# Source factors gathered in written-out code, and the first layer norm of the layer 1 edges moved to ScalarE and VectorE

**Trace summary.** How to read it: one execution, slowest core, us unless ns; L and a number is a source line. 1 busy time by engine, 2 the same in 40 slices (tenths; PEclk the granted TensorE clock), 3 DMA queues, 4 the chain that set the end, 5 groups by cost and what they waited for, 6 DMA issues and landing times. The chain is left out here.

```text
span 2995.1 us, 68851 instructions
## 1 busy us (share of the span) xinstructions
PE 2439.1 (81%) x14998; PEld 2030.7 (68%) x14998; DVE 2291.4 (77%) x9604; ACT 1788.1 (60%) x4904; POOL 2388.4 (80%) x2287
## 2 busy tenths in 40 slices
PE   2320888888886688888888579999999999999997
PEld 1110777767775477777777468888888888888886
DVE  7980455545553699999999469999999999999998
ACT  1210444444443344444444358888888888888888
POOL 6766677778886588888888478888888888888887
PEclk9999999999998799999999889999999999999999
DMA  5870678878886355554555466666666666666664
GB/s 210 352 314 4 156 190 196 199 185 202 200 200 164 70 86 83 84 85 82 86 84 84 42 180 219 217 221 218 219 216 218 216 221 220 218 217 217 218 218 162
DMA packets 401150, 521.96 MB, mean 174 GB/s; under 512 B 174667, under 2 KB 256849, under 8 KB 401105
## 3 DMA queue, kind: packets, MB, share of 16 engines
q1 hardware_dynamic: 317936, 453.21, 46.6%
q0 software_dynamic: 81536, 67.80, 16.8%
q10 hardware_dynamic: 1632, 0.46, 0.1%
HBM read 263.43 MB, written 257.40 MB: 174 GB/s over the span
## 5 line engine op out<-in xcount | busy, mean ns | idle before, releaser
L1364 PEld LDWEIGHTS pair<-n1w,n_x1T 128*128 128x128 f32 x2352 | 363.9, 191 | 72.5
L1364 PE MATMUL pair<-n1w,n_x1T 128*128 128x192 f32 (+2 forms) x2352 | 405.8, 322 | 0.0
L1422 ACT ACTIVATE n_x<-n_y,n_shift,n_rstd 128x160 f32<-128x160 f32 x784 | 344.0, 509 | 101.9 <-POOL n_shift L1313 101.8
L584 POOL DMA_INDIRECT d_agg<-total,rows x196 | 313.5, 1600 | 101.2 <-issue 47.7
L930 POOL DMA_INDIRECT d_agg<-g_total,g_rows x196 | 316.3, 1614 | 88.3 <-issue 68.7
L1364 PE MATMUL pair<-n0w,n_xT 128*128 128x160 f32 (+3 forms) x2352 | 367.6, 306 | 1.6 <-ACT n_xT L1413 1.6
L1311 POOL TENSOR_TENSOR n_rstd<-n_var,n_half 128x8 f32<-128x8 f32 (+1 forms) x199 | 323.9, 1628 | 40.0 <-DVE n_var L1463 37.8
L1431 ACT ACTIVATE n_res<-n_z,n_shift,n_rstd 128x160 f32<-128x160 f32 x784 | 346.5, 531 | 2.7 <-POOL n_shift L1313 2.7
L1364 PEld LDWEIGHTS pair<-n0w,n_xT 128*128 128x128 f32 x2352 | 330.1, 192 | 12.8 <-ACT n_xT L1413 2.4
L1326 POOL TENSOR_TENSOR n_b<-n_b,n_x 128x640 f32<-128x640 f32 x196 | 302.7, 1544 | 15.4
L1472 DVE SCALAR_TENSOR_TENSOR n_y<-pair,n_a,n_b 128x160 f32<-128x160 f32 x784 | 246.9, 378 | 72.7 <-PE pair L1364 67.0
(11 more groups left out here) (199 smaller groups left out, 6509.1 us busy)
## 6 DMA issues: line engine op xcount, KB each, us to landing
d_agg<-zero SPq DMA_DIRECT2D x196, 384.0 KB
n_s<-d_agg SPq DMA_DIRECT2D x196, 384.0 KB, 3.4
d_agg<-zero SPq DMA_DIRECT2D x98, 644.0 KB, 3.5
n_s<-d_agg SPq DMA_DIRECT2D x196, 322.0 KB, 3.3
n_x<-in_x SPq DMA_DIRECT2D x196, 320.0 KB, 3.0
out<-n_res SPq DMA_DIRECT2D x196, 320.0 KB, 2.2
d_ybase<-yb SPq DMA_DIRECT2D x98, 160.0 KB
g_yb<-d_ybase SPq DMA_DIRECT2D x98, 160.0 KB, 2.2
```

The costliest lines, as they stand in the source:

```text
L584: pool.indirect_dma_start(t["agg0"], at, total[:, q.h, j, :], None, compute_op=ALU.add).then_inc(s[f"sc{q.h}"], 16)
L1364: return pe.matmul(o[:, d, c0:c0 + width], xTs[:, chunk * P:chunk * P + P], w[:, at:at + width], start=start, stop=stop, skip_group_check= ...
L1422: ins = act.activation(x1[:, q.h3, j, :], y[:, q.h, j, :], ACT.Identity, bias=shift[:, q.h, J + j:J + j + 1], scale=rstd[:, q.h, J + j:J + ...
```

**Old kernel.**

| | before |
|---|---|
| time, median of 3 runs | 2989.03 us (2985.26 to 2999.97) |
| profiled execution, its time / its span | 2996.89 us / 2995.1 us |
| busy share of the span: PE, DVE, ACT, POOL | 81%, 77%, 60%, 80% |
| mean granted TensorE clock | 0.978 |
| 0 to 230 us (preparation, without its end): PE, DVE, ACT, POOL busy | 66.04, 189.16, 40.70, 158.96 us |
| VectorE's idle time at the start of the next stage (its first `idx` copy) | 81.0 us |
| DMA throughput in the first four slices of 74.9 us | 210, 352, 314, 4 GB/s |
| 1010 to 1700 us (layer 1 edges): PE, DVE, ACT, POOL busy of 690 us | 588.32, 623.32, 327.73, 547.93 us |
| two starts of the same VectorE line (L1160), one pair apart | 1299.33 and 1306.31 us |

**Reference program.**

```
x = _layernorm(x + layer0(x, node_vec1, edge_attr_4, edge_attr_8, ..., src, dst))
x = _layernorm(x + layer1(x, node_vec1, src, dst, edge_attr_4, edge_attr_64, ...))

# layer 1, for each edge (a is node_vec1; e0 and e1 are the columns 0 and 1:4 of edge_attr_4)
h_s = s @ lin1_ws * a / 8                  # of the source node's x, after the first layer norm
h_v = einsum(v, lin1_wv) * a / sqrt(32)
w = silu(edge_scalars @ fc_w1 / 8) @ fc_w2 / 8
m_s1 = w1 * h_s[src] * e0
m_s2 = w4 * einsum(h_v[src], e1) / 3
m_v1 = w2 * h_s[src] * e1
m_v2 = w3 * h_v[src] * e0
m_v3 = w5 * cross(h_v[src], e1) / 2
agg = segment_sum(cat(...), dst) / 4
```

**Modification.** In the preparation, the source factors are gathered straight from the index table `src` into `a_src`, by 196 gathers written out one after the other, with a wait on the batch of seven before the last; the copy of the indices into a small buffer, the copy of the values out of one, and the loop are gone. In the layer 1 edges: two transfers write the edge's four attributes, and two of them again, into `ye` (six buffers instead of two), where VectorE had copied them from `e4`; the reciprocal root is made on VectorE by three steps of Newton's iteration from an integer seed, where GpSimd had used a power; and ScalarE makes `x1` by four activations with a scale and a bias per partition, where VectorE had used four operations. VectorE makes scale and bias (`ra`, `off`). The diff, cut to its core:

```diff
...
-                def gather(q):
-
-                    pool.tensor_copy(idx[:, q.h, :], k["src"][:, bass.ds(q.g * AT, AT)]).then_inc(s_idx, 1)
-                    pool.wait_ge(s_idx, q.g + 1)
-                    if not (isinstance(q.g, int) and q.g < 2):
-                        pool.wait_ge(s_kept, q.g - 1)
-                    pool.sem_inc(s_passed, 1)
-                    for j in range(AT):
-                        at = bass.IndirectOffsetOnAxis(ap=idx[:, q.h, j:j + 1], axis=0)
-                        pool.indirect_dma_start(got[:, q.h, j:j + 1], None, t["node_vec1"], at).then_inc(s_got[q.h], 16)
-
-                def keep(q):
-                    pool.wait_ge(s_got[q.h], (q.u + 1) * 16 * AT)
-                    pool.tensor_copy(k["a_src"][:, bass.ds(q.g * AT, AT)], got[:, q.h, :]).then_inc(s_kept, 1)
-
                 pool.wait_ge(s_src, 1)
-                passes(pool, TILES // AT, [(1, gather), (0, keep)])
+                for j in range(TILES):
+                    h, u = j // AT % 2, j // AT // 2
+                    if j % AT == 0 and u > 0:
+                        pool.wait_ge(s_got[h], u * 16 * AT)
+                    at = bass.IndirectOffsetOnAxis(ap=k["src"][:, j:j + 1], axis=0)
+                    pool.indirect_dma_start(k["a_src"][:, j:j + 1], None, t["node_vec1"], at).then_inc(s_got[h], 16)
+                for h in range(2):
+                    pool.wait_ge(s_got[h], 16 * (TILES // 2))
...
-                    for name, to in (("edge_attr_4", e4), ("edge_attr_64", e64)):
+                    for name, to, c0, n in (("edge_attr_4", ye[:, q.h6, :, 0:4], 0, 4), ("edge_attr_4", ye[:, q.h6, :, 4:6], 1, 2),
+                                            ("edge_attr_64", e64[:, q.h, :, :], 0, 64)):
                         if last(q):
                             e = 2 * (PAIRS - 1) * P
-                            sp.dma_start(to[:, q.h, 0, :], t[name][e:e + P, :]).then_inc(s[f"ein{q.h}"], 16)
-                            sp.dma_start(to[0:TAIL, q.h, 1, :], t[name][e + P:EDGES, :]).then_inc(s[f"ein{q.h}"], 16)
+                            sp.dma_start(to[:, 0, :], t[name][e:e + P, c0:c0 + n]).then_inc(s[f"ein{q.h}"], 16)
+                            sp.dma_start(to[0:TAIL, 1, :], t[name][e + P:EDGES, c0:c0 + n]).then_inc(s[f"ein{q.h}"], 16)
                         else:
-                            v = t[name][bass.ds(q.g * (2 * P), 2 * P), :].rearrange("(j p) c -> p j c", j=2)
-                            sp.dma_start(to[:, q.h, :, :], v).then_inc(s[f"ein{q.h}"], 16)
-
-                passes(sp, PAIRS, [(5, load), (3, load_edges)])
+                            v = t[name][bass.ds(q.g * (2 * P), 2 * P), c0:c0 + n].rearrange("(j p) c -> p j c", j=2)
+                            sp.dma_start(to, v).then_inc(s[f"ein{q.h}"], 16)
+
+                passes(sp, PAIRS, [(5, load), (3, load_edges)], 5)
...
-                def root(q):
-
-                    if q.h == 1:
-                        pool.wait_ge(s["var"], q.g + 1)
-                        if not first(q, 2):
-                            pool.wait_ge(s["ra"], q.g - 1)
-                        pool.tensor_tensor(rstd[:, :, :], var[:, :, :], half[:, :].rearrange("p (g j) -> p g j", g=2),
-                                           ALU.pow).then_inc(s["rstd"], 1)
+                        pool.wait_ge(s["msg"], q.g - 5)
+                        pool.memset(ye[:, q.h6, 1, :], 0.0).then_inc(s["pad"], 1)
...
-                passes(pool, PAIRS, [(2, pad), (-1, scatter), (5, gather(0)), (5, gather(1)), (4, root)])
+                passes(pool, PAIRS, [(2, pad), (-1, scatter), (5, gather(0)), (5, gather(1))])
...
+                def norm(q):
+
+                    act.wait_ge(s["off"], q.g + 1)
+                    if not first(q, 2):
+                        act.wait_ge(s["xTp"], q.g - 1)
+                    for j in range(2):
+                        for of, c0, n in ((0, S * j, S), (S, 2 * S + VC * j, VC)):
+                            ins = act.activation(x1[:, q.h, c0:c0 + n], y[:, q.h3, j, of:of + n], ACT.Identity,
+                                                 bias=off[:, q.h, j:j + 1], scale=ra[:, q.h, j:j + 1])
+                    ins.then_inc(s["x1"], 1)
+
...
-                                    (0, scalars_out), (2, turned), (0, equal)], 5)
+                                    (0, scalars_out), (2, norm), (2, turned), (0, equal)], 5)
...
+                def root(q):
+
+                    if q.h == 1:
+                        n = 10
+                        v = var[:, :, :].rearrange("p g j -> p (g j)")
+                        dve.wait_ge(s["var"], q.g + 1)
+                        dve.tensor_scalar(seed[:, :], v.bitcast(I32), -0.5, float(0x5F3759DF), ALU.mult, ALU.add)
+                        dve.tensor_scalar(neg[:, :], v, -0.5, None, ALU.mult).then_inc(s["step"], 1)
+                        dve.wait_ge(s["step"], q.u * n + 1)
+                        for i, (old, new) in enumerate(((seed[:, :].bitcast(F32), r1[:, :]), (r1[:, :], r2[:, :]),
+                                                        (r2[:, :], rstd[:, :, :].rearrange("p g j -> p (g j)")))):
+                            dve.tensor_tensor(sq[:, :], old, old, ALU.mult).then_inc(s["step"], 1)
+                            dve.wait_ge(s["step"], q.u * n + 3 * i + 2)
+                            dve.tensor_tensor(t1[:, :], sq[:, :], neg[:, :], ALU.mult).then_inc(s["step"], 1)
+                            dve.wait_ge(s["step"], q.u * n + 3 * i + 3)
+                            dve.scalar_tensor_tensor(new, t1[:, :], 1.5, old, ALU.add, ALU.mult).then_inc(s["step"], 1)
+                            dve.wait_ge(s["step"], q.u * n + 3 * i + 4)
+
                 def norm(q):
 
-                    dve.wait_ge(s["rstd"], q.u + 1)
-                    dve.tensor_tensor(ra[:, :], rstd[:, q.h, :], k["a_src"][:, bass.ds(q.g * 2, 2)], ALU.mult).then_inc(s["ra"], 1)
+
+                    if not first(q, 2):
+                        dve.wait_ge(s["x1"], q.g - 1)
+                    dve.tensor_tensor(ra[:, q.h, :], rstd[:, q.h, :], k["a_src"][:, bass.ds(q.g * 2, 2)], ALU.mult).then_inc(s["ra"], 1)
                     dve.wait_ge(s["ra"], q.g + 1)
-                    if not first(q, 2):
-                        dve.wait_ge(s["xTp"], q.g - 1)
-                    for j in range(2):
-                        for of, c0, n in ((0, S * j, S), (S, 2 * S + VC * j, VC)):
-                            ins = dve.tensor_scalar(x1[:, q.h, c0:c0 + n], y[:, q.h, j, of:of + n], mv[:, q.h, j, 0:1],
-                                                    ra[:, j:j + 1], ALU.subtract, ALU.mult)
-                    ins.then_inc(s["x1"], 1)
-
-                def attributes(q):
-                    dve.wait_ge(s[f"ein{q.h}"], (q.u + 1) * 32 + 32 * last(q))
-                    dve.tensor_copy(ye[:, q.h, :, 0:3], e4[:, q.h, :, 1:4])
-                    dve.tensor_copy(ye[:, q.h, :, 3:5], e4[:, q.h, :, 1:3])
-                    dve.tensor_copy(ye[:, q.h, :, 5:6], e4[:, q.h, :, 0:1]).then_inc(s["ye"], 1)
+                    dve.scalar_tensor_tensor(off[:, q.h, :], mv[:, q.h, :, 0], -1.0, ra[:, q.h, :], ALU.mult,
+                                             ALU.mult).then_inc(s["off"], 1)
 
                 def product(q):
+                    dve.wait_ge(s[f"ein{q.h}"], (q.u + 1) * 48 + 48 * last(q))
...
-                passes(dve, PAIRS, [(1, attributes), (1, product), (2, norm), (4, layer0), (0, vectors_out)])
+                passes(dve, PAIRS, [(2, norm), (1, product), (4, layer0), (4, root), (0, vectors_out)])
...
```

More of the change, by code:

```diff
@@ L154, in prepare @@
         below = sb("below", [P, 3, P])
-        idx = sb("a_idx", [P, 2, AT], I32)
-        got = sb("a_got", [P, 2, AT])
         earlier = sb("earlier", [P, PAIRS, 3])
@@ L160, in prepare @@
         s_idf, s_turned, s_ids_up = sem("s_idf"), sem("s_turned"), sem("s_ids_up")
-        s_src, s_idx, s_kept, s_passed = sem("s_src"), sem("s_idx"), sem("s_kept"), sem("s_passed")
+        s_src, s_passed = sem("s_src"), sem("s_passed")
         s_got = [sem("s_got0"), sem("s_got1")]
@@ L808, in edges1 @@
         a2 = sb("g_a2", [P, TILES])
-        half = sb("g_half", [P, 4])
-        e4 = sb("g_e4", [P, 2, 2, 4])
+        neg = sb("g_neg", [P, 4])
+        seed = sb("g_seed", [P, 4], I32)
+        sq = sb("g_sq", [P, 4])
+        t1 = sb("g_t1", [P, 4])
+        r1 = sb("g_r1", [P, 4])
+        r2 = sb("g_r2", [P, 4])
         e64 = sb("g_e64", [P, 2, 2, 64])
-        ye = sb("g_ye", [P, 2, 2, 6])
+        ye = sb("g_ye", [P, 6, 2, 6])
         al = sb("g_al", [P, 2])
-        y = sb("g_y", [P, 2, 2, FEAT])
+        y = sb("g_y", [P, 3, 2, FEAT])
         stats = sb("g_stats", [P, 2, 6])
@@ L818, in edges1 @@
         rstd = sb("g_rstd", [P, 2, 2])
-        ra = sb("g_ra", [P, 2])
+        ra = sb("g_ra", [P, 2, 2])
+        off = sb("g_off", [P, 2, 2])
         x1 = sb("g_x1", [P, 2, 2 * FEAT])
@@ L845, in edges1 @@
```

(76 more changed lines are left out.)

**Outcome.** Change in run time: +5.2%.

| | before | after |
|---|---|---|
| time, median | 2987.87 us (4 runs, 2985.26 to 2999.97) | 3151.78 us (4 runs, 3125.44 to 3162.98) |
| ratio, 95% interval | | 1.0518 [1.0453, 1.0584] |
| span of the profiled execution | 2995.1 us | 3151.2 us |
| mean granted TensorE clock | 0.978 | 0.958 |
| busy share: PE, DVE, ACT, POOL | 81%, 77%, 60%, 80% | 79%, 72%, 61%, 74% |

The account below looks back on a forecast made before the run. It took a loop through ScalarE and TensorE, no longer VectorE, to set the pace of the layer 1 edges. Sum: 2989 - 27 (preparation) + 125 (loop) = about 3087 us, between 3035 and 3125, chance of slower 0.88.

Parts of the forecast that it names:

- The gathers of the preparation: Preparation, GpSimd: copies and waits of 36.4 us go, usual gaps of about 9 us come back; -27 us.
- VectorE, predicted to have 0.1 us a pair less: Layer 1 edges: VectorE loses normalisation and three copies, gains 1.2 us of small operations; 0.1 us gain if it set the pace.
- The ring: Layer 1 edges: ScalarE's late normalisation delays TensorE's transposes and next output products; 1.3 us for each of 98 pairs, +125 us.
- a slack of 0.41 us: Layer 1 edges: the time TensorE waits for VectorE, taken as all the delay the loop can absorb, 0.41 us.
- The four activations: Layer 1 edges, ScalarE: normalisation of x1 in 64 and 96 columns, estimated at 0.3 to 0.4 us from start to start.
- The strongest way to the other side: Layer 1 edges: loop looser than read, VectorE keeps the pace, 27 and 9 us gained, 2953 us; chance of faster 0.09.

Follow-up runs that it names:

- the second set of runs: The kernel after, unchanged, run again on a chip beside the kernel before: 3156.48 us against 3000.36 us, ratio 1.0535.

**Why the prediction was right in its direction and mechanism and too small in its size.**

The measured time was 3151.78 us, 163.9 us above the time before; the prediction was 3087 us, about 99 us above the time before, and its upper end was 3125 us.

**The main cause.** ScalarE normalises x1 in the layer 1 edges right behind its copy of the scalar messages, and that copy waits for TensorE's output products. TensorE's transposes of x1 wait for the four activations (1.79 us idle, none before), and since each engine keeps its order, the next output products come later too. That closes a ring through the two engines. A pass, the work on one pair of tiles, takes 8.26 us at the full clock, where it took 7.07 us; and with the longer wait in each pass, TensorE's granted clock fell in 39 of the first 94 passes, which take 9.83 us. With this part of the change alone in the kernel before, the time went from 3011.0 to 3170.5 us; with the same work one place earlier in ScalarE's order, ahead of that copy, it was 3006.1 us against 3000.4 us (ratio 1.0018 [0.9991, 1.0044]).

**The gathers of the preparation, predicted at -27 us: right to a few us.** Written out alone in the kernel before, they took 24.4 us off (2986.6 against 3011.0 us). The estimate was the copies and the waits behind them, less the usual gap between two issues. It had no term for the gathers themselves, which took 192.4 us instead of 188.4 us.

**VectorE, predicted to have 0.1 us a pair less: right in sum.** Its busy time in the layer 1 edges went from 638.7 to 627.6 us, 0.11 us for each of 98 pairs. It no longer set the pace, as predicted. But it had not set it alone in the kernel before either: with the normalisation on ScalarE ahead of the scalar messages, VectorE had about 0.8 us a pair less to do, and the time stayed (3006.1 against 3000.4 us). What else held the pace there is open; GpSimd is likely, as most of the idle time before its transfers in that stage (123.2 of 149.1 us in the kernel before) is gaps in which it waited for nothing that the profile shows.

**The ring, predicted at 1.3 us a pair, +125 us: right, with some luck in the size.** Passes at the full clock are 1.19 us longer, over 97 distances 115 us. The prediction had the transposes come 1.5 to 2.0 us later, less a slack of 0.41 us, TensorE's wait for VectorE. Measured against the copy of the scalar messages they come 1.91 us later (1.76 us behind its start instead of 0.15 us ahead of it), so about 0.7 us was taken up on the way round. The delay was at the upper end of its range and the slack was larger than read, and the two partly cancelled. The four activations were estimated at 0.3 to 0.4 us from start to start, from one row of 160 columns; they take 1.49 us together. The Trainium skill ("ScalarE: Activation LUTs", section "What ACT_TABLE_LOAD costs") gives 186 ns plus 0.833 ns a column for one activation with immediate scale and bias, about 93 ns more for each per-partition pointer operand, and an overlap of about 93 ns between one and the next. By that, as an estimate, an activation with both takes 425 ns for 64 columns and 452 ns for 96, and four take about 1.5 us. This trace agrees: 426 to 457 ns each, 1.49 us for the four.

**The step that failed: the sum had no term for TensorE's clock.** The clock stands nowhere in it, so every pass is counted at the full clock, at which the layer 1 edges of the kernel before ran (granted clock 1.00 from 1010 to 1700 us). With 1.79 us of idle time in each pass the clock did not stay there: the granted clock of the whole stage was 0.91, 39 of the first 94 passes took 9.83 us instead of 8.26 us, and 39 times 1.57 us is 61 us. As TensorE is on the ring, each stretched product counts. Ten transposes in that gap whose result nothing reads brought the clock back to 1.00 and removed all slow passes, 58 us in the trace (with them the kernel took 3094.6 us, 83.6 us above the kernel before instead of 156 to 164 us). Why the clock falls in about four passes of ten and not in the others stays open. The Trainium skill ("TensorE: Matmul & The Clock Gate", section "What's actually happening") says that throttled is the default state and activity releases the throttle; the two kernels agree with it, as they differ only in TensorE's activity and have granted clocks of 1.00 with the transposes and 0.90 to 0.93 without. With the 58 us the forecast would have been 3145 us.

**The strongest way to the other side, 2953 us with more slack in the ring and the pace still VectorE's, fell:** there was more slack than read, about 0.7 us instead of 0.41 us, but it is well under the 1.91 us by which the transposes came later.

**What the prediction did not see:** Newton's chain, the eleven small operations on VectorE that make the reciprocal root, stands ahead of the vector messages in VectorE's order. With the normalisation one place earlier in the whole change, this second ring shows: TensorE waits 2.11 us and more for the messages, the passes alternate between about 6.2 us and 8.3 to 11 us, and the time is 3100.0 us, still 89 us above the kernel before (3011.0 us). The layer 1 edges are 102 us longer in it, and the gathers give some 24 us back. Of the 102 us about 67 us are, by an estimate from the trace, again the lower clock: 36 of the first 94 passes take 10.48 us, where the others with a root take 8.61 us. In the measured kernel this chain adds little: at the place where TensorE would wait for the messages, its weight load was idle for 0.15 us in a pass with a root, and with Newton's chain and the new transfers left out, the layer 1 edges take 857.4 us from the first copy of the scalar messages to the last, against 861.7 us with them.

**What to carry to other kernels.**

When work moves to an engine with idle time, look at what stands ahead of it in that engine's order and what waits for that: here the same four activations a pass cost nothing that shows ahead of a waiting copy and about 159 us behind it. Follow the ring once around, through every engine's fixed order, and compare its length with the pace of the fullest engine before counting a gain there. If the ring gets longer and TensorE idles in it, ask also whether its clock will hold; the price here was half as much again (58 us on 115 us).

**What the runs showed of the hardware.**

- TensorE's granted clock fell in the middle of steady work, where a pass of 8.3 us had one wait of 1.8 us and one of 0.6 us, and only in part of the passes: 39 of 94, and 39 again in the second set of runs. Each such pass cost about 1.6 us.
- Ten more transposes in each of those waits, with the wait for x1 shortened to 0.7 us, kept the granted clock at 1.00.
- Small dependent operations on VectorE, 128 x 4 values, take 0.16 us each and start 0.19 to 0.20 us apart. The eleven of a root, 2.05 us from the seed to the start of the next operation, do what one power on GpSimd did in 1.06 us.
- Four activations of 64 and 96 columns with a scale and a bias per partition take 426 to 457 ns each and 1.49 us together on ScalarE, where four operations on VectorE took 1.02 us.
- Ten transposes of 128 columns into an unused part of PSUM took 1.26 us and left the pass as long as it was, 8.28 against 8.26 us.
